# Eight K transfers of one stack issued by ScalarE, and an earlier wait for Q on SyncE

**Trace summary.** The page is one execution under the profiler, slowest core; times in us unless marked ns, Lnnn a source line. Parts: engine busy times, 40 slices in busy tenths (PEclk is TensorE's granted clock), DMA queues, the critical chain, the costliest instruction groups (busy, mean ns, idle before and its releaser), DMA issues.

```text
span 747.9 us, 16454 instructions
## 1 busy us (share of the span) xinstructions
PE 728.9 (97%) x6106; PEld 349.6 (47%) x6106; DVE 467.4 (62%) x936; ACT 597.4 (80%) x679; POOL 16.8 (2%) x21
## 2 busy tenths in 40 slices
PE   9899999999999999999999999999999999999995
PEld 5532343383334733356333743338333473333474
DVE  4551685458754787447774578545885477654875
ACT  3597799868998599976999689986899859999763
POOL 0000000000000000000000000000000000000000
PEclk9999999999999999999999999999999999999998
DMA  8995698236971389524793349913697028961001
GB/s 271 172 233 111 147 194 144 83 57 164 185 158 47 65 180 192 126 45 126 144 175 108 56 129 185 158 61 56 162 192 151 13 57 186 179 158 57 1 1 60
DMA packets 42195, 93.23 MB, mean 125 GB/s; under 512 B 10928, under 2 KB 23728, under 8 KB 38832
## 3 DMA queue, kind: packets, MB, share of 16 engines
q1 hardware_dynamic: 42032, 92.52, 56.6%
q10 hardware_dynamic: 128, 0.26, 0.3%
HBM read 38.21 MB, written 4.19 MB: 57 GB/s over the span
## 4 chain that ended last, share of the span: by engine, by line
issue 95%; PE 2%; DVE 1%; POOL 0%; ACT 0%; POOLq 0%; ACTq 0%
PE slot L401 1%; PE bank L412 1%; POOL rstd L285 0%; PE slot L412 0%; DVE ctx_s L927 0%; DVE x_parts L1054 0%; DVE ctx_s L1074 0%; DVE ctx_s L1085 0%; POOLq L287 0%; ACT hf L784 0%; DVE h_parts L1068 0%; ACT h_parts L791 0%; PE bank L354 0%; ACT x_parts L778 0%; POOLq L285 0%
## 5 line engine op out<-in xcount | busy, mean ns | idle before, releaser
L773 ACT ACTIVATE probs<-slot 128x1024 f32<-128x1024 f32 x512 | 483.3, 1030 | 48.5 <-PE slot L377 46.0
L388 PE MATMUL bank<-probs,v_aug 128*32 128x512 f32 x2048 | 254.5, 597 | 0.1
L377 PE MATMUL slot<-q_stack,k_stack 64*128 64x512 f32 x1024 | 178.9, 438 | 6.7 <-ACT probs L773 4.6
L377 PEld LDWEIGHTS slot<-q_stack,k_stack 64*128 64x128 f32 x1024 | 82.8, 184 | 161.0 <-ACT probs L773 131.8
L388 PEld LDWEIGHTS bank<-probs,v_aug 128*32 128x32 f32 x2048 | 55.6, 109 | 96.9 <-issue 73.5
L784 ACT ACTIVATE hf<-slot,b_s,alpha 128x512 f32<-128x512 f32 x64 | 49.1, 777 | 34.3 <-DVE h_parts L1063 28.3
L401 PE MATMUL slot<-x_parts,w_sign 128*128 128x512 f32 x256 | 72.2, 413 | 0.7 <-DVE x_parts L1054 0.7
L337 PE MATMUL bank<-wv,ctx_s 128*32 128x256 f32 x1024 | 67.6, 383 | 0.0
L412 PEld LDWEIGHTS slot<-w_sign,h_parts 128*128 128x128 f32 x448 | 58.5, 188 | 6.2 <-DVE h_parts L1063 2.2
L412 PE MATMUL slot<-w_sign,h_parts 128*128 128x256 f32 x448 | 61.1, 283 | 0.0
L401 PEld LDWEIGHTS slot<-x_parts,w_sign 128*128 128x128 f32 x256 | 45.7, 188 | 14.4 <-issue 6.6
(11 more groups left out here) (127 smaller groups left out, 560.1 us busy)
## 6 DMA issues: line engine op xcount, KB each, us to landing
k_stack<-k_split SPq DMA_DIRECT2D x200, 128.0 KB, 4.7
q_stack<-q_split SPq DMA_DIRECT2D x252, 64.0 KB, 3.0
stage<-in_mask SPq DMA_DIRECT2D x16, 512.0 KB, 4.5
xnT<-in_mask SPq DMA_DIRECT2D x16, 512.0 KB, 5.8
ctx_s<-in_ctx_t SPq DMA_DIRECT2D x7, 1024.0 KB, 4.9
k_stack<-k_split SPq DMA_DIRECT2D x112, 64.0 KB, 2.3
xn<-in_x SPq DMA_DIRECT2D x9, 512.0 KB, 3.6
y<-in_x SPq DMA_DIRECT2D x7, 512.0 KB, 4.7
```

What stands on the lines that cost most here:

```text
L377: done = nc.tensor.matmul(slot_of(e, last)[:, a * S:(a + 1) * S], k_stack[ROWS * a:ROWS * (a + 1), p, kc * P:(kc + 1) * P], q_stack[ROWS * ...
L388: last = nc.tensor.matmul(bank[g % 2][32 * h:32 * h + 32, :], v_aug[:, kc, g % 2, (g // 2) * GH + h, :], probs[:, e % 8, (h % 2) * S:(h % ...
L773: nc.scalar.activation(probs[:, e % 8, :], slot_of(e, last)[:], ACT.Exp, scale=SCALE).then_inc(exp_done, 1)
```

**Old kernel.**

| what | value |
|---|---|
| time, median of 3 runs | 753.08 us (749.29 to 754.11) |
| the profiled execution: its time, its span | 750.09 us, 747.9 us |
| TensorE matmuls (PE), busy | 728.9 us, 97% |
| ScalarE (ACT), busy | 597.4 us, 80% |
| VectorE (DVE), busy | 467.4 us, 62% |
| K transfers issued by SyncE, of 128 KB | 200, median 4.7 us to landing |
| Q transfers issued by SyncE, of 64 KB | 252, median 3.0 us to landing |

**Task.**

```python
# x (8, 512, 256), ctx (8, 1024, 256), mask (8, 512, 1024) of zeros
def layer(x, ctx, mask):
    xn = layernorm(x)
    q = heads(xn @ Wq.T + bq)            # 16 heads of 16 channels
    k = heads(ctx @ Wk.T + bk)
    v = heads(ctx @ Wv.T + bv)
    scores = einsum('bhnd,bhtd->bhnt', q, k) * 0.25 + mask
    o = einsum('bhnt,bhtd->bhnd', softmax(scores), v)
    x = x + merge(o) @ Wo.T + bo
    xn = layernorm(x)
    h = gelu(xn @ binarize(w1).T + b1)   # binarize(w) = mean(|w|, 1) * sign(w)
    return x + h @ binarize(w2).T + b2
```

**Change tried.** Three things are changed, all ahead of the loop over batches. SyncE waits for the high parts of Q before its four Q transfers of stack 0, which read only high parts; the wait for the low parts comes after the load of the next batch's x. The eight K transfers of stack 1 leave SyncE. ScalarE issues four of them after its two absolute values and before the high parts of Q, and the other four after its Q transfers.

```diff
@@ SyncE
             sp.wait_ge(k_lo, 4)
             stack_k(0)
-            sp.wait_ge(q_lo, 2)
+            sp.wait_ge(q_hi, 2)
             stack_q(0, range(2))
             load_x(1, xn, x_loaded)
-            stack(1)
+            sp.wait_ge(q_lo, 2)
+            stack_q(1)
             sp.wait_ge(alpha_ready, 2)
@@ ScalarE
             k_high(0, 3, half_slot(1, 1))
+            def stack_k1(rows):
+                act.wait_ge(k_lo, 4)
+                for r in rows:
+                    for odd in range(2):
+                        act.dma_start(k_stack[ROWS * odd + DH * r:ROWS * odd + DH * (r + 1), 2:4, :].bitcast(F32),
+                                      k_split[DH * (2 + odd):DH * (3 + odd), r % 2, :, :]).then_inc(stack_ready[1], 16)
+
             act.wait_ge(w2_loaded, 16)
             for half, to in enumerate((y, xn2)):
                 last = nc.scalar.activation(to[:].rearrange("p m c -> p (m c)"), w2t_raw[:, half, :], ACT.Abs)
             last.then_inc(abs_ready, 1)
+            stack_k1(range(0, 2))
             q_high(0, 0, half_slot(2, 0))
             q_high(0, 1, half_slot(2, 1))
             act.wait_ge(q_lo, 2)
...
                     act.dma_start(q_stack[ROWS * odd + DH * r:ROWS * odd + DH * (r + 1), 0:2, :].bitcast(F32),
                                   q_split[DH * odd:DH * (odd + 1), 1, :, :]).then_inc(stack_ready[0], 16)
+            stack_k1(range(2, 4))
             nc.scalar.activation(act_idle, zero[:], ACT.Exp)
             iteration(0, None, True, False)
```

**After the run.**

| | before | after |
|---|---|---|
| time, median of 8 runs | 751.65 us (749.29 to 754.20) | 757.08 us (756.29 to 758.17) |
| profiled execution, span | 747.9 us | 754.1 us |
| first scores start | 28.10 us | 33.32 us |

A forecast was written before the change was run, and what follows sets the result against it. It took TensorE's matmuls (97% busy) to bound the kernel, and the transfers building the stacks to bound the opening. A 0.3 us later start less 1.0 us regained gave -0.7 us: 752.4 us, range 748.5 to 756.0.

The forecast's parts named there:

- I count a later start of 0.3 us.: Opening, first batch: low parts still gate stack 0 and extra K enters busy DMA engines, so first scores start 0.3 us later.
- strongest way to the other side: Opening: K queued ahead of Q delays stack 0 by 2.5 us, 0.5 MB at 200 GB/s, ending at 754.6 us.
- Its four Q transfers can go 0.75 us sooner.: SyncE, stack 0: waiting for high parts (20.90) instead of low parts (21.65) frees its Q transfers 0.75 us sooner.
- Four fit roughly between its absolute values and Q.: ScalarE, opening: four of eight added K issues, about 0.7 us each, fit roughly between its absolute values and Q.
- Every further transfer of SyncE moves some 5 us up.: SyncE, after its Q transfers: without eight K issues (5.82 us), later transfers, last Q stack included, come some 5 us earlier.
- That wait should vanish: 1.0 us.: First batch, at 65.11 us: ScalarE's 1.02 us wait for the last Q stack disappears, gaining 1.0 us.

**Why the prediction was wrong.**

The change made the kernel slower by 5.4 us, ratio 1.0072 (1.0051 to 1.0093), where 0.7 us of gain was forecast, in a range that ended at 756.0. (The forecast started from 753.08 us, the median of three runs of the kernel before; over eight runs it is 751.65.) The main cause is the four K transfers of stack 1 that ScalarE issues ahead of Q. They put half a megabyte into DMA engines that were already 0.97 busy, in front of and beside stack 0, the Q and K parts of the first group of heads, for which TensorE waits. With SyncE's earlier wait and these four alone on ScalarE the kernel took 755.75 us, ratio 1.0053 (1.0036 to 1.0071); with the earlier wait and all K on SyncE, 753.0 us, ratio 1.0012 (0.9991 to 1.0033). With the same four cut to an eighth of their bytes, and the rest sent behind Q, it took 751.09 us, which is no slower than before (ratio 0.9978, 0.9953 to 1.0003).

**"I count a later start of 0.3 us."** This is the term that failed. The prediction had seen that the engines were 0.97 busy, and then priced half a megabyte more at 0.3 us. The first scores start at 33.32 us, not 28.10: 5.2 us. The forecast's own strongest way to the other side, K ahead of Q delaying stack 0 by its full transfer time, had the mechanism, at 2.5 us, the bytes at 200 GB/s; the measurement is twice that. From 14 us to the first scores the engines moved 3.23 MB in place of 2.73, which at the old mean of 193 GB/s is 2.6 us; but the mean also fell to 167 GB/s, which is the rest. Why it fell was not settled. The busy share of 0.97 between 15 and 21 us gave the warning; after the change it read 1.10 there.

The Trainium skill says in "DMA: Bandwidth & Descriptors", under "Issuing engines are not separate DMA queues", that DMAs started by different engines run on the same 16 DMA engines and interleave, and that starting them from several engines saves only the time of starting them. The trace agrees on the sharing: K of stack 0 took 7.3 us to land in place of 3.9, beside ScalarE's K. Even the time of starting grew: SyncE's eight issues of it took 8.80 us in place of 5.82.

**"Its four Q transfers can go 0.75 us sooner."** They went 1.9 us later, at 23.57 in place of 21.68. The wait was no longer what held them: SyncE's eight K issues ahead of them took 8.80 us in place of 5.82, since issues got slower while ScalarE issued K beside them. The high parts were ready at 21.52, and even the low parts at 22.38. In a kernel with this wait alone the Q transfers did go sooner, at 21.53, and still nothing was won: 753.0 us, ratio 1.0012 (0.9991 to 1.0033). In the traced run, the longest of its ten at 754.68 us, the next load of x slipped ahead of ScalarE's last Q transfer, which then took 6.9 us to land, and the first scores started at 31.36. Two other kernels with the load in that place show the same (6.8 and 5.9 us), against 4.2 us at most before, where the load was issued behind. So the late wait seems to have kept that load back without saying so; no run moved the load alone.

**"Four fit roughly between its absolute values and Q."** ScalarE's four early K issues were priced at 0.7 us each and took up to 2.25; ScalarE came to the high parts of Q at 20.25 us in place of 18.46, and the low parts were 0.73 us late. This is at most a small part of the 5.2 us.

**The clock was left out.** The forecast let a late start cost only its own length. After 6.83 us without a matmul, TensorE's granted clock was 0.50 (1.2 GHz) from 33.3 to 37.5 us, and the thirteenth exponential began 14.88 us behind the first scores, not 12.65. With TensorE kept busy until shortly before the start by wider matmuls whose product nobody uses, the clock was 1.00 and the distance 12.66 again: 2.2 us for the clock, in the trace. The ten runs of that kernel split in two sets (753.8 to 754.8 us, and 758.3 to 761.2 at a lower mean clock), so its median, 756.52 us, does not show the gain.

**"Every further transfer of SyncE moves some 5 us up."** It did not: the first load of weights behind stack 1 moved up by 2.5 us, from 35.39 to 32.89, and the load of the next context by 1.05, from 51.16 to 50.11. The last Q stack, on which the forecast's gain rests, was begun 1.1 us sooner and its issues ended 1.2 us later, at 64.36 in place of 63.17. SyncE's issues themselves got slower: the eight Q issues ahead of the context took 8.71 us in place of 6.33.

**"That wait should vanish: 1.0 us."** ScalarE's wait of 1.02 us for the last stack did vanish, but by luck and not by the forecast's reason: that stack was not built sooner, and ScalarE came to it 6.3 us later. The sum of the trace is 5.2 + 2.2 - 1.0 = 6.4 us, for 6.2 of span.

What the loss owes to the other four K transfers, behind Q, is not separated: 757.08 us with all eight and 755.75 with the early four alone have overlapping intervals (1.0051 to 1.0093, and 1.0036 to 1.0071). With all eight behind Q the kernel took 753.85 us, ratio 1.0027 (1.0006 to 1.0047); there ScalarE was issuing until 32.40 us, though the first scores had started at 29.71.

**What to carry to other kernels.**

A second issuing engine adds no DMA bandwidth: where the engines' busy share is near one, price a transfer that moves ahead of the critical one at least at its bytes over the measured rate, and allow for the rate to fall (here from 193 to 167 GB/s). Before a wait is removed, look at what else stands behind it in that queue, since it may be keeping a large load out of the way of a small transfer that everyone waits for. And a gap on TensorE costs more than its length when the granted clock falls in it (here 2.2 us beside 5.2).

**What the runs showed of the hardware.**

- An issue is not of fixed length: a K issue on SyncE took 0.58 to 1.24 us with the queues as before, and up to 1.96 us while ScalarE issued K beside it, where ScalarE's own took up to 2.25.
- Twenty-four matmuls (96 instructions of TensorE) added ahead of the loop made the kernel 3.6% slower, ratio 1.0356 (1.0305 to 1.0407). Three stops of TensorE inside the loop, up to 4.7 us long, are 13.8 us of it, and instruction loads went from 20 to 47. Making the twelve matmuls there wider, with no instruction added, left them at 20. The Trainium skill says in "Runtime: NRT & Kernel Launch", under "Instruction fetch mechanics", that a taken branch to a page outside the window held forces a fetch before execution can go on. The loads and stops agree with this; that it is the loop's branch was not tried.
- Runs of one kernel differ by some 5 us along with the clock: of 19 runs of the kernel before, the three at a mean granted clock of 0.997 or 0.998 took 748.9 to 750.3 us, and the five at 0.992 took 754.8 to 755.3. In between the order is loose: the four at 0.996 took 749.5 to 753.9.
